# Taking the products of identity and identity out of two stages of a graph network kernel

## Chip, cores and metric

The kernel runs on one core of one Trainium2 chip. The metric is the device time of one execution in microseconds (us). Three runs of the kernel before gave 8383.39, 8387.61 and 8395.68 us; the median is 8387.61.

## What is computed

A residual network of four graph layers over N = 6250 nodes with 128 features and E = 106250 edges (sorted by destination, each node with one self-loop). Ahead of each layer stands a layer norm with a ReLU.

- Layer 0 is two GATv2 convolutions. For each edge, with 8 heads of 16 channels and then 1 head of 64:

```python
e = jax.nn.leaky_relu(xl[src] + xr[dst], NEG_SLOPE)      # 0.2
logits = jnp.einsum('ehc,hc->eh', e, att)
m = jax.ops.segment_max(logits, dst, num_segments=N)
ex = jnp.exp(logits - m[dst])
denom = jax.ops.segment_sum(ex, dst, num_segments=N)
alpha = ex / denom[dst]
msg = xl[src] * alpha[..., None]
out = jax.ops.segment_sum(msg, dst, num_segments=N)
```

- Layer 1 is one GCN convolution with a layer norm.
- Layer 2 takes two arrays of edge features:

```python
pos_e = x_feat[src] + edge_attr
v = jax.nn.gelu(pos_e @ W1.T + b1, approximate=False) * bases
aggr = jax.ops.segment_sum(v, dst, num_segments=n_nodes)
```

followed by two products with batch norms on the nodes.
- Layer 3 is three GCN convolutions.

## The kernel before, in words

The edges lie in 880 tiles of 128 edges; a group is GT = 4 tiles, so there are 220 groups. The program is written engine by engine with semaphores. `pipeline` (L112 to L128) runs a stage as a software pipeline: in step t it calls each piece of its list, in the order of the list, for group t - late, where late is the number beside the piece. What one engine does in a step is therefore the pieces that belong to it, in the list's order.

Two kinds of stage matter here. Both gather, for each edge, the row of its source node out of a table in HBM. `gather` (L1023 to L1036) issues four indirect DMAs a group on GpSimd (the profile's POOL); the ring has DEEP = 12 groups, and before it writes a slot again it waits for whoever emptied it.

**The logit stages** (`gat_logits`, L1742; run twice, for 8 heads and for 1, 220 steps each). Per group: `gather_rows` (POOL; it waits for the store `kept` of the group twelve back); `fetch_locals` and `fetch_keys` (DMAs on SyncE, the profile's SP); `copy_blocks` (ScalarE, ACT, L1797: the destination rows of the group's four blocks); `turned_hots` (VectorE, DVE, L1789: one-hot columns); `pick` (TensorE, PE): it waits until `leaky` of the group three back has emptied the PSUM tile `picked[slot]`, then multiplies identity by identity into each quarter of `picked[slot]` (L1806), then waits for `oht`, `blocks` and the gathered rows, and per tile adds two products in `picked` (L1812: destination rows by one-hots, with `start=True`; L1813: gathered rows by identity). `scale_down` (ACT, L1819) and `leaky` (DVE, L1825) make the leaky ReLU; `weigh` (PE, L1833) multiplies by the attention vector; `copy_logits` (ACT, L1839) puts the logits beside the gathered rows; `keep` (SP, L1929) stores both in HBM, which frees the ring's slot; `turn_logits` (PE, L1844), `copy_rows` (ACT, L1851) and `store_rows` (SP, L1939) store them once more, turned. `spread_weights` (PE, L1872, one product in every second step) and `twins` (DVE, L1889 and L1893) are there only in the first 160 and 140 steps of the two stages.

**The pair stage** (`pair_pass`, L1620, 220 groups, once). Per group: `gather_rows` (POOL; it waits for `sum_up` of the group eleven back); `fetch` (SP, L1656: four DMAs of edge features); `turn_attr` (PE, L1670: four transposes); `copy_attr` (ACT, L1677); `times_w` (PE, L1685: products into `pre`); `sum_up` (DVE, L1694: `pre` and gathered rows); `gelu` (ACT, L1698); `times_base` (DVE, L1704); `hots` (DVE, L1045); `products` (PE, L1718: one-hots by values, into `sums`); `occupy` (PE, L1644: four products of identity and identity into the PSUM tile `unread`); `add` (DVE, L1063).

Between these stages lie others that the diff doesn't touch: `edge_max` and the weighted sums of each GAT convolution (to about 2400 us and from 4100 to 4510 us), a pass of layer 1, and the three passes of layer 3 (from about 6850 us).

On TensorE a product of single-precision values of 128 by 128 shows as two MATMUL records and two LDWEIGHTS records.

Of the kernel before, what the change touches and what calls it, by code (L numbers as in the profile page):

```python
# [19 lines left out]
P = 128  # L20
# [6 lines left out]
GT = 4  # L27
# [79 lines left out]
def wait(eng, sem, value):  # L107

    if not (isinstance(value, int) and value <= 0):
        eng.wait_ge(sem, value)  # L110


def pipeline(nc, pieces):


    most = max(late for _, late in pieces)

    def step(turn, u):
        for piece, late in pieces:
            slot = (u - late) % RING  # L120
            own = turn + (u - late - slot) // RING
            q = own * RING + slot
            if isinstance(q, int) and not 0 <= q < GROUPS:
                continue
            piece(q, slot, own)

    for t in range(GROUPS + most):
        step(t // RING, t % RING)  # L128


def gnn(nc, A, out):
    S = Sems(nc)
    ve, ac, pe, po, sp = nc.vector, nc.scalar, nc.tensor, nc.gpsimd, nc.sync
    with ExitStack() as ctx:
        def sb(name, shape, dt=F32):
            return ctx.enter_context(nc.sbuf_tensor(name, shape, dt))
# [5 lines left out]
        ident = sb("ident", [P, P])  # L142
# [68 lines left out]
        def psum(stack, name, shape):  # L211
            named[0] += 1
            return stack.enter_context(nc.psum_tensor(f"{name}_{named[0]}", shape, F32))
# [812 lines left out]
        def gather(tab, rows, width, q, wait_for):  # L1026


            slot = q % DEEP
            wait_for()  # L1030
            settle(po, "pool")
            for j in range(GT):
                po.indirect_dma_start(rows[:, slot, j, 0:width], None, tab,  # L1033
                                      bass.IndirectOffsetOnAxis(ap=SRC[:, q * GT + j:q * GT + j + 1], axis=0)
                                      ).then_inc(S(f"gathered{slot}"), 16)

        def gathered(eng, q):
            eng.wait_ge(S(f"gathered{q % DEEP}"), 16 * GT * (q // DEEP + 1))
# [581 lines left out]
        def pair_pass(acc):  # L1620
# [10 lines left out]
            with ExitStack() as ps:  # L1631
                turned = [psum(ps, f"turned{i}", [P, GT, P]) for i in range(2)]
                pre = [psum(ps, f"pre{i}", [P, GT, P]) for i in range(2)]
                sums = [psum(ps, f"sums{i}", [P, GT, P]) for i in range(2)]
                unread = psum(ps, "unread", [P, P])
                adder = Adder(acc, sums, D, "v_free")

                def gather_rows(q, slot, turn):
                    gather(table, R, D, q, lambda: wait(po, S("summed"), q - DEEP + 1))

                def occupy(q, slot, turn):

                    for j in range(GT):
                        pe.matmul(unread[:, :], ident[:, :], ident[:, :], start=True, stop=True)  # L1644

                def fetch(q, slot, turn):
                    at = nc.values_load_multi_w_load_instructions(
# [78 lines left out]
                def load_ahead():  # L1726
                    for tile, name in ((wmat_l, "W2"), (wbias_l, "W3")):
                        sp.dma_start(tile[:, :], A["L2_gnn_" + name]).then_inc(S("for_norms"), 16)
                    for i, names in enumerate((("b2", "g1", "be1"), ("b3", "g2", "be2"))):
                        for j, name in enumerate(names):  # L1730
# [2 lines left out]

                load_ahead()
                pipeline(nc, [(gather_rows, 0), (fetch, 0), (turn_attr, 1), (copy_attr, 1),
                              (times_w, 2), (times_base, 3), (sum_up, 2), (gelu, 2), (hots, 2), (products, 3), (occupy, 3),
                              (add, 4)])
                ve.wait_ge(S("added"), GROUPS * GT)
                sp.wait_ge(S("for_norms"), 16 * 8)
# [2 lines left out]
        def gat_logits(tab, XR, H, C, half):  # L1742
# [25 lines left out]
            with ExitStack() as ps:  # L1768
                picked = [psum(ps, f"picked{i}", [P, GT * P]) for i in range(4)]
# [31 lines left out]
                def pick(q, slot, turn):  # L1801


                    wait(pe, S("leaky"), q - 3)
                    for j in range(GT):
                        pe.matmul(picked[slot][:, j * P:(j + 1) * P], ident[:, :], ident[:, :], start=True, stop=True)  # L1806
                    pe.wait_ge(S("oht"), q + 1)
                    pe.wait_ge(S("blocks"), q + 1)
                    gathered(pe, q)
                    for j in range(GT):  # L1810
                        z = picked[slot][0:W, j * P:(j + 1) * P]
                        pe.matmul(z, XRB[q % 3][:, j, :], OHT[:, slot, j, :], start=True, stop=False)  # L1812
                        m = pe.matmul(z, R[:, q % DEEP, j, :], ident[:, :], start=False, stop=True)  # L1813
                    m.then_inc(S("picked"), 1)
# [129 lines left out]
                if not half:  # L1944
                    places_in_adjacency()
                pipeline(nc, [(gather_rows, 0), (fetch_locals, 0), (fetch_keys, 0), (fill_one, 0), (copy_blocks, 0),
                              (turned_hots, 1), (pick, 1), (spread_weights, 2), (scale_down, 2), (leaky, 3), (twins, 2), (weigh, 4), (copy_logits, 4),
                              (turn_logits, 5), (copy_rows, 5), (keep, 5), (store_rows, 6)])

# [669 lines left out]
        def two_norms(rows, halves):  # L2619
# [12 lines left out]
            with ExitStack() as ps:  # L2632
# [132 lines left out]
                for c in range(CHUNKS):  # L2765
# [20 lines left out]
                   (A["L1_gnn_b"], D, [lambda: ve.tensor_tensor(Xn, Xn, wide(wbias_l[:, :]), ALU.add)]))  # L2786
        into_pair_pass()
        pair_pass(accn)
        begin()
        halves = st[2][:, 0:6 * NB].rearrange("p (b n) -> p b n", b=NB)  # L2790
# [36 lines left out]
```

## Time and profile before

| what | value |
|---|---|
| median of three runs | 8387.61 us |
| the profiled execution | 8393.41 us |
| its span, first to last instruction | 8391.6 us |
| TensorE (PE) busy | 6423.8 us, 77% |
| weight loads (PEld) busy | 5158.0 us, 61% |
| GpSimd (POOL) busy | 4675.1 us, 56% |
| VectorE (DVE) busy | 3743.8 us, 45% |
| ScalarE (ACT) busy | 2148.9 us, 26% |
| mean granted clock of TensorE | 0.827 |

The logit stages lie at about 165 to 1800 us and 2420 to 4066 us of the span, the pair stage at 5255 to 6731 us.

The rows below are of five views. The page's costliest groups and the tile view give instructions of one line together: busy time, mean length, idle time of the engine ahead of them and what ended most of it. The waits view gives for each engine and line what it waited for: us in total, times, longest. The windows view gives for a stretch of the span its length, then the busy time (and the number of records) of PE, PEld, DVE, ACT and POOL in this order, the granted clock (1.00 is 2.4 GHz, 0.50 is 1.2 GHz), the busy share of the DMA engines and the GB/s they moved. The timeline gives records in order of their start: start, length, engine, line, operation, tiles, number of records put together, and in brackets the engine's idle time ahead and what ended it. "issue" there means that the engine waited for nothing that the profile shows.

### The profile page before, as it was taken

The numbers are of one execution on the slowest core, as the hardware profiler recorded it, in microseconds if no ns is written. First come the engines' busy times: TensorE is split into PE (matmuls) and PEld (weight loads), VectorE is DVE, ScalarE is ACT, GpSimd is POOL, SyncE is SP. The second block draws the span as 40 slices with busy tenths as digits, with TensorE's granted clock in tenths as the row PEclk, the third lists the DMA queues.
The fourth block names the chain that finished last, engine by engine and source line by source line (L and its number), as shares of the span: only waits on it lengthen the run. The fifth ranks groups of instructions, "written<-read, shape, count | busy, mean of one in ns | idle before, by whom it ended". The sixth has DMA issues, their size and how long they took to land. (4 is left out here: it accounts for less than half of the span.)

```text
span 8391.6 us, 123422 instructions
## 1 busy us (share of the span) xinstructions
PE 6423.8 (77%) x35774; PEld 5158.0 (61%) x35774; DVE 3743.8 (45%) x12987; ACT 2148.9 (26%) x6981; POOL 4675.1 (56%) x4391
## 2 busy tenths in 40 slices
PE   2787888746757888888786887476666788988898
PEld 2676777645645666766575887466666644544445
DVE  5334343148953444311588335344444553333333
ACT  3222222228941222222597002111111130000000
POOL 2455555568875555555687552566666526366363
PEclk8677777868967777777898899677777789999999
DMA  5566654357742333322454664444444547877777
GB/s 197 168 190 202 202 173 124 106 91 147 143 61 66 75 76 75 71 59 58 62 76 58 236 217 160 117 121 121 121 121 121 121 148 258 275 243 262 245 263 244
DMA packets 904056, 1232.21 MB, mean 147 GB/s; under 512 B 230601, under 2 KB 640861, under 8 KB 890407
## 3 DMA queue, kind: packets, MB, share of 16 engines
q1 hardware_dynamic: 607544, 887.00, 33.3%
q0 software_dynamic: 207392, 219.55, 14.6%
q10 hardware_dynamic: 88428, 117.57, 4.1%
q8 instruction: 295, 4.83, 0.2%
q14 instruction: 397, 3.25, 0.1%
HBM read 987.45 MB, written 237.38 MB: 146 GB/s over the span
## 5 line engine op out<-in xcount | busy, mean ns | idle before, releaser
L1033 POOL DMA_INDIRECT ACC<-table,TABS x1760 | 1686.6, 958 | 1539.7 <-DMA kept<-ACC 924.3
L1348 POOL DMA_INDIRECT BUF<-table,TABS x840 | 795.7, 947 | 813.2 <-DMA table<-ACC 260.1
L1033 POOL DMA_INDIRECT BUF<-table,TABS x880 | 869.0, 988 | 620.7 <-DVE BUF L1694 309.8
L1114 POOL DMA_INDIRECT adjacency<-TABS x600 | 1021.5, 1702 | 262.9 <-issue 230.0
L1889 DVE SCALAR_TENSOR_TENSOR BUF<-BUF,TABS,wspread 128x128 bf16<-128x128 f32 (+1 forms) x600 | 325.8, 543 | 1340.4 <-issue 1167.9
L1813 PE MATMUL picked<-ident,ACC 128*128 128x128 f32 (+1 forms) x3520 | 836.2, 324 | 62.1 <-issue 61.0
L1806 PE MATMUL picked<-ident 128*128 128x128 f32 x3520 | 689.7, 344 | 157.5 <-issue 142.2
L1806 PEld LDWEIGHTS picked<-ident 128*128 128x128 f32 x3520 | 567.1, 238 | 298.5 <-issue 294.6
L2181 PE MATMUL asum<-BUF 128*128 128x144 f32 x3520 | 553.4, 302 | 171.0 <-DVE BUF L2159 130.4
L1812 PE MATMUL picked<-G,OH 128*128 128x128 f32 (+1 forms) x2352 | 573.1, 331 | 144.8 <-DVE G L1789 85.4
L1813 PEld LDWEIGHTS picked<-ident,ACC 128*128 128x128 f32 (+1 forms) x3520 | 622.4, 206 | 77.0 <-issue 76.1
L1833 PEld LDWEIGHTS lcol<-attT,BUF 128*128 128x128 f32 (+1 forms) x3520 | 486.1, 212 | 224.6 <-issue 218.8
L1839 ACT ACTIVATE ACC<-lcol 128x32 f32<-128x32 f32 (+1 forms) x440 | 81.7, 186 | 2113.3 <-DMA G<-kept 705.4
L2181 PEld LDWEIGHTS asum<-BUF 128*128 128x128 f32 x3520 | 469.5, 195 | 202.1 <-issue 195.1
L1718 PE MATMUL sums<-BUF,OH 128*128 128x128 f32 x1760 | 335.4, 351 | 329.1 <-DVE BUF L1704 311.4
L2127 ACT ACTIVATE BUF<-iota_row,TABS 128x128 f32<-128x128 f32 x1760 | 558.2, 388 | 69.0 <-PEq L89 69.0
L1833 PE MATMUL lcol<-attT,BUF 128*128 128x8 f32 (+1 forms) x3520 | 507.4, 266 | 63.0 <-ACT BUF L1851 38.6
L1825 DVE TENSOR_TENSOR BUF<-BUF,picked 128x512 f32<-128x512 f32 (+1 forms) x440 | 298.7, 679 | 516.3 <-ACT BUF L1819 369.3
L1812 PEld LDWEIGHTS picked<-G,OH 128*128 128x128 f32 (+1 forms) x2352 | 403.3, 206 | 194.5 <-DVE G L1789 97.6
L1718 PEld LDWEIGHTS sums<-BUF,OH 128*128 128x128 f32 x1760 | 297.6, 255 | 348.7 <-issue 348.7
L1063 DVE TENSOR_TENSOR ACC<-ACC,asum 128x144 f32 (+1 forms) x1760 | 463.0, 263 | 87.6 <-issue 13.5
L1262 PE MATMUL sums<-ACC,BUF 128*128 128x128 f32 x3332 | 437.3, 291 | 83.2 <-issue 45.2
(406 smaller groups left out, 11328.8 us busy)
## 6 DMA issues: line engine op xcount, KB each, us to landing
TABS<-adjacency SPq DMA_DIRECT2D x272, 512.0 KB
BUF<-in_edge_pair SPq DMA_DIRECT2D x880, 128.0 KB
BUF<-adjacency SPq DMA_DIRECT2D x102, 1024.0 KB
BUF<-adjacency SPq DMA_DIRECT2D x204, 512.0 KB
adjacency<-zeros ACTq DMA_DIRECT2D x44, 1792.0 KB
G<-adjacency SPq DMA_DIRECT2D x136, 512.0 KB
kept<-ACC SPq DMA_DIRECT2D x220, 272.0 KB
G<-kept SPq DMA_DIRECT2D x220, 272.0 KB
```

The costliest lines, as they stand in the source:

```text
L1033: po.indirect_dma_start(rows[:, slot, j, 0:width], None, tab, bass.IndirectOffsetOnAxis(ap=SRC[:, q * GT + j:q * GT + j + 1], axis=0)).the ...
L1063: ve.tensor_tensor(at, at, self.from_[:, j, 0:self.width], ALU.add).then_inc(S("added"), 1)
L1114: po.indirect_dma_start(adj_flat, bass.IndirectOffsetOnAxis(ap=PLACE[:, k:k + 1], axis=0), TOTAL[:, k:k + 1], None, compute_op=ALU.add).th ...
L1262: m = pe.matmul(sums[:, j, 0:P], RA[n % len(RA)][:, (i * w + j) * P:(i * w + j + 1) * P], xw[:, b + i, :], start=b + i == 0, stop=b + i == ...
L1348: po.indirect_dma_start(R[:, q % deep_ring, j, :], None, table, bass.IndirectOffsetOnAxis(ap=SRC[:, k:k + 1], axis=0)).then_inc(S(f"gather ...
L1718: m = pe.matmul(sums[h][:, j, :], OH[:, h, j, :], V[:, q % 3, j, :], start=True, stop=True)
L1806: pe.matmul(picked[slot][:, j * P:(j + 1) * P], ident[:, :], ident[:, :], start=True, stop=True)
L1812: pe.matmul(z, XRB[q % 3][:, j, :], OHT[:, slot, j, :], start=True, stop=False)
L1813: m = pe.matmul(z, R[:, q % DEEP, j, :], ident[:, :], start=False, stop=True)
L1833: m = pe.matmul(lcol[slot % 2][:, j * H:(j + 1) * H], Z[:, q % 3, j * P:(j + 1) * P], attT[0:W, 0:H], start=True, stop=True)
L2127: ac.activation(HOT[:, slot, j, :], iota_row[:, :], ACT.Abs, scale=-1.0, bias=LOCAL[:, bass.ds(q * GT + j, 1)]).then_inc(S("gap"), 1)
L2181: m = pe.matmul(sums[slot % 2][:, j, 0:WIDE], HOT[:, slot, j, :], RHS[:, slot, j, :], start=True, stop=True)
```

## The change

The two runs of products whose result is overwritten or never read are taken out: `occupy` with its tile `unread` and its place in the pair stage's list, and the loop over L1806 in `pick`. All waits and semaphores stay, and so does the order of everything else.

```diff
@@ -1632,16 +1632,10 @@
                 sums = [psum(ps, f"sums{i}", [P, GT, P]) for i in range(2)]
-                unread = psum(ps, "unread", [P, P])
                 adder = Adder(acc, sums, D, "v_free")
...
-                def occupy(q, slot, turn):
-
-                    for j in range(GT):
-                        pe.matmul(unread[:, :], ident[:, :], ident[:, :], start=True, stop=True)
-
@@ -1733,7 +1727,7 @@
-                              (times_w, 2), (times_base, 3), (sum_up, 2), (gelu, 2), (hots, 2), (products, 3), (occupy, 3),
+                              (times_w, 2), (times_base, 3), (sum_up, 2), (gelu, 2), (hots, 2), (products, 3),
@@ -1802,8 +1796,6 @@
                     wait(pe, S("leaky"), q - 3)
-                    for j in range(GT):
-                        pe.matmul(picked[slot][:, j * P:(j + 1) * P], ident[:, :], ident[:, :], start=True, stop=True)
                     pe.wait_ge(S("oht"), q + 1)
                     pe.wait_ge(S("blocks"), q + 1)
                     gathered(pe, q)
```

## Rows read from the trace of the kernel before

**Rows 1.** The page's costliest groups: TensorE's records of L1806.

```profile
L1806 PE MATMUL picked<-ident 128*128 128x128 f32 x3520 | 689.7, 344 | 157.5 <-issue 142.2
```

**Rows 2.** The tile view of `unread`: durations in ns (least, median, most), first and last start.

```profile
L1644 PE MATMUL unread<-ident x1760: 274/275/421, 5283.3 to 6729.7; 128*128 128x128 f32 x196
```

**Rows 3.** The waits of POOL, whole span: us in total, times, longest.

```profile
POOL ACC L1033 <- DMA kept<-ACC: 924.3, 213, 22.0
...
POOL BUF L1033 <- DVE BUF L1694: 309.8, 103, 10.4
```

**Rows 4.** The windows view: both logit stages, early and late, and the weighted sums.

```profile
200.00:1400.00 1200.00, 967.39 (x5572) 825.89 (x5573) 472.83 (x1605) 288.41 (x1111) 613.62 (x646) 0.75 0.58 179
1450.00:1750.00 300.00, 229.55 (x1463) 206.55 (x1463) 50.46 (x86) 77.03 (x301) 163.26 (x172) 0.81 0.44 103
2600.00:3500.00 900.00, 779.64 (x4448) 625.21 (x4447) 371.86 (x1274) 201.25 (x889) 496.64 (x510) 0.79 0.33 76
3600.00:3950.00 350.00, 287.83 (x1755) 239.99 (x1754) 60.80 (x103) 81.82 (x364) 192.38 (x203) 0.79 0.26 59
4100.00:4450.00 350.00, 287.65 (x1867) 249.61 (x1867) 289.66 (x1680) 344.39 (x1125) 289.21 (x185) 0.98 0.51 76
```

**Rows 5.** The timeline of TensorE in the tail of the first logit stage.

```profile
1771.70 1.16 PE L1806 MATMUL picked<-ident 128*128 128x128 f32 x8
1772.70 0.39 PE L1812 MATMUL picked<-G,OH 128*128 128x128 f32 x2
...
1775.71 1.16 PE L1806 MATMUL picked<-ident 128*128 128x128 f32 x8
```

**Rows 6.** The timeline of a stretch of the first logit stage, several engines.

```profile
1510.24 0.38 PE L1806 MATMUL picked<-ident 128*128 128x128 f32 x1
...
1511.67 0.27 PE L1806 MATMUL picked<-ident 128*128 128x128 f32 x1 [1.04 <-issue]
...
1521.08 0.20 ACT L1839 ACTIVATE ACC<-lcol 128x32 f32<-128x32 f32 x1 [10.60 <-remote]
...
1524.20 0.94 POOL L1033 DMA_INDIRECT ACC<-table,TABS  x1 [5.86 <-DMA kept<-ACC]
```

**Rows 7.** The windows view of L1872 (`wspread`) alone: TensorE, weight loads, clock, DMA.

```profile
200.00:1400.00 1200.00, 96.53 (x158) 24.88 (x158) 0.75 0.58 179
...
2600.00:3500.00 900.00, 77.59 (x126) 20.12 (x126) 0.79 0.33 76
```

**Rows 8.** The timeline of the head of the pair stage (SPq is SyncE's sequencer).

```profile
5256.22 0.95 POOL L1033 DMA_INDIRECT BUF<-table,TABS  x1 [0.31 <-issue]
...
5259.51 59.39 SPq L1656 DMA_DIRECT2D BUF<-in_edge_pair  x20
```

**Rows 9.** The timeline inside the pair stage: even `sum_up`, a removed run, a gather.

```profile
5883.60 0.69 DVE L1694 TENSOR_TENSOR BUF<-pre,BUF 128x512 f32<-128x512 f32 x1 [5.98 <-DMA BUF<-adjacency]
...
5896.66 0.69 DVE L1694 TENSOR_TENSOR BUF<-pre,BUF 128x512 f32<-128x512 f32 x1 [6.02 <-DMA BUF<-adjacency]
...
5902.16 1.82 PE L1644 MATMUL unread<-ident 128*128 128x128 f32 x8
...
5907.87 0.95 POOL L1033 DMA_INDIRECT BUF<-table,TABS  x1 [0.30 <-issue]
```

**Rows 10.** The windows view of three neighbouring stretches of the first logit stage.

```profile
1502.00:1514.20 12.20, 9.16 (x73) 8.16 (x73) 3.48 (x6) 4.22 (x17) 8.12 (x9) 1.00 0.50 147
1514.20:1524.40 10.20, 6.17 (x24) 5.39 (x24) 0.69 (x1) 1.74 (x7) 3.43 (x5) 0.50 0.22 65
1524.45:1534.60 10.15, 8.33 (x63) 7.10 (x62) 1.67 (x3) 1.86 (x7) 7.32 (x8) 1.00 0.42 104
```

**Rows 11.** The timeline of TensorE: single runs of the first logit stage.

```profile
1369.69 2.07 PE L1872 MATMUL wspread<-BUF,ones 1*128 1x512 f32 x2
...
1382.65 1.12 PE L1872 MATMUL wspread<-BUF,ones 1*128 1x512 f32 x2
...
1538.69 2.08 PE L1806 MATMUL picked<-ident 128*128 128x128 f32 x8
```

## The prediction

> **What bounds the kernel now.** I read the costliest groups of the page first. The products that go are a real load: in the logit stages 689.7 us of busy TensorE [rows 1], in the pair stage 1760 records of 275 ns at the high clock [rows 2]. But the engine with the longest waits is POOL, so the second view is its waits: the gathers of the logit stages waited 924.3 us, in 213 pieces, for the store `kept` of a group twelve back, and those of the pair stage 309.8 us, in 103 pieces, for `sum_up` of a group eleven back [rows 3]. POOL has a floor of its own: a gather of 0.95 us and 0.30 us until the next begins [rows 8, 9]; four of them make 5.0 us a group.
>
> The third view is the table by stage [rows 4]. POOL's count there, divided by four, is the number of groups, and the stretch divided by that number is the pitch, the time of one group. Logits of the first layer: 1200 / 161.5 = 7.43 us early, 300 / 43 = 6.98 late; of the second: 900 / 127.5 = 7.06 early, 350 / 50.75 = 6.90 late. All are above 5.0, and the rest, about 2.1 us, is what the 213 waits make: 924.3 / 213 = 4.34 us each, 440 / 213 = 2.07 groups to one wait.
>
> The fourth view, the timeline, says what ends these waits. Where no gathers are left (the tail of layer 1), TensorE does one step in 4.01 us, the eight records of the change being 1.16 of it [rows 5]. While POOL gathers without a stop it is different: TensorE gets out one record every 1 to 2 us, idle by "issue", that is, waiting for nothing the profile shows; and ScalarE's copy of the logits comes after 10.60 us of idling, when POOL itself has stopped (for 5.86 us, until `kept` landed) [rows 6]. That this is POOL's doing and not TensorE's shows at the head of the pair stage, where TensorE has nearly nothing to do: there twenty small DMA issues of SyncE take 59.39 us beside back-to-back gathers [rows 8]. So a logit cycle has two parts: gathers that choke the other engines, and a pause in which these catch up until `kept` lets POOL go on. Only what shortens the catching up shortens the cycle.
>
> **The change part by part.** No wait, no semaphore and no queue moves; two things leave TensorE's queue.
>
> Pair stage, 4 products (8 records) a group. The cycle is two groups: `sum_up` of even groups starts at 5883.60 and at 5896.66, 13.06 us apart [rows 9], of which eight gathers are 10.0 us and the pause 309.8 / 103 = 3.0 us [rows 3]. The pause ends with `sum_up` of the cycle's first group, whose products `pre` stand ahead of the removed ones. In this cycle the clock was low when the removed run began at 5902.16 and took 1.82 us [rows 9]. Without it, and with the clock low throughout, what follows for the second group (transposes, four records, 0.9 us; `pre` and `sums`, eight records each of the same form, 1.82 us each) ends by 5906.7, while POOL is still gathering until 5908.8 [rows 9]. So the removal changes nothing that POOL waits for: 0 us, and the cover is its 10 us of gathers. Bounds: 110 cycles x 0.9 us (half of 1.82) = -100 if half a run per cycle came forward after all; and if the clock stays low in the tail, where no gathers cover it, 11 groups x 0.9 = +10. I take 0, to which the 13 us made of POOL's own terms are nearest.
>
> Logit tails: some 11 steps in each of two stages after the last gather, TensorE-bound at 4.01 us; a run of the removed records holds up the next records by 1772.70 - 1771.70 = 1.00 us [rows 5]. 11 x 1.00 x 2 = -22 us, the second layer's tail taken to be like the first's (an estimate).
>
> Logit steady part, 440 - 2 x 23 = 394 groups. Bounds: zero, if all of the run lies in the choked part, and the whole run. Per group it is 689.7 / 440 = 1.57 us of busy TensorE [rows 1]. How much of a microsecond of TensorE work turns into pitch is shown by something the kernel itself leaves out: `wspread` is there only in the early part of each stage, 96.53 / 161.5 = 0.60 us a group in layer 1 and 77.59 / 127.5 = 0.61 in layer 2 [rows 7]; where it ends, the pitch falls by 0.45 and by 0.16 us [rows 4]. That is 0.75 and 0.26 us per us, with granted clocks of 0.75 early against 0.81 late, and 0.79 against 0.79. VectorE's `twins` end there too, and in layer 1 the DMA share falls from 0.58 to 0.44, so both overstate, layer 1's more. I take the lower: 1.57 x 0.26 = 0.41 us a group, 394 x 0.41 = **-162 us**. Upper end: 1.57 x 0.75 x 394 = -464. In terms of waits, -0.41 is 4.34 x (1/2.07 - 1/2.57): POOL would stop every 2.57 groups and wait some 760 us instead of 924.
>
> Sum: 0 - 22 - 162 = -184 from this execution's own time, 8393.4 (the span of 8391.6 and 1.8 around it): 8209. The median of the runs is 5.8 below that execution, so **8204**.
>
> **What speaks against it: the clock.** The granted clock of the logit stages is 0.75 to 0.81, a mix of 1.2 and 2.4 GHz [rows 4]. It falls in a choked stretch and is back after a dense one: 12 us with 73 records at 1.00, the next 10 us with 24 records at 0.50, the 10 us after these at 1.00 [rows 10]. At the low level the removed run takes 2.08 us against 1.16, and `wspread` 2.07 against 1.12 [rows 5, 11]. The removed records are 4 of the 17 products of a step, and among its densest. By the Trainium skill, page "TensorE: Matmul & The Clock Gate", section "Part 1: The HAM clock gate", the throttled state is the default, and activity releases it; by that rule a step with fewer products may leave the engine slow. The trace bears it out in one direction (the clock falls where records are sparse) and not in the other: the late parts, without `wspread`, hold 0.81 and 0.79, and the weighted sums from 4100, without any such products, 0.98 [rows 4].
>
> What it would cost, from rows: without the run a step takes 4.01 - 1.00 = 3.0 us at the high clock and, by the ratio 2.07 / 1.12, 5.55 at the low one. `wspread` comes every second group, half of 1.12 or of 2.07 more: 3.56 and 6.59. TensorE is now busy 967.4 / 161.5 = 5.99 us a group in layer 1 and 779.6 / 127.5 = 6.11 in layer 2, early [rows 4]; the other 1.44 and 0.95 us of the pitch are loss. With that loss kept, today's 5.99 is reached again at 3.56 + 0.80 x 3.03: 80% of the steps at the low clock, a granted clock of 0.56 over the time. My forecast (5.58) stands at 0.61; an unchanged 0.75 would make the step 4.62 and the pitch 1.37 less.
>
> **Rivals.**
> - *The clock stays low* (slower). All steps at 1.2 GHz and the whole loss kept: 6.59 + 1.44 = 8.03 and 6.59 + 0.95 = 7.54 in the early parts, +0.60 and +0.48, over some 300 groups +162; late 5.55 + 1.64 = 7.19 and 5.55 + 1.23 = 6.78, +0.21 and -0.12, over 94 groups +4; in the tails 22 x 1.54 = +34. Together +200, 8588. A slower step hides part of the loss; with half of this sum 8488, which I take. It decides below a granted clock of about 0.56. For: the sparse stretches at 0.50. Against: once POOL pauses, a step without the run has no gaps [rows 5]. Chance 0.24.
> - *Nothing beyond the tails*: the logit cycle, like the pair's, is gathers and choke, and the run lies in time that TensorE had anyway (between its records stand gaps of 1.04 us of "issue" [rows 6]). 8366 to 8388, about 8370. For: the pair stage's cycle. Against: `wspread`. Chance 0.14.
> - *The clock holds and the whole run is on the path*: 0.8 to 1.37 us a group, -315 and -540 with -22 for the tails: 8051 to 7826. For: layer 1's 0.75 us per us. Against: layer 2's 0.26. Chance 0.16.
> - *The change does not do what it says*: somebody needs these products. `picked` is written again with `start=True` right behind, `unread` by nothing else, and no semaphore hangs on either. Then 8388. Chance 0.04.
>
> **How the numbers follow.** The forecast, 8110 to 8300, has 0.42. The range leaves out the part of the third rival below 8000 (0.09) and the upper half of the first (0.11, above 8490): 8000 to 8490. Faster by over 0.2% (17 us, about what a measurement of this kernel can tell from no change): 0.42 + 0.16 + 0.05 of the tail case = 0.63; within it 0.09 + 0.04 = 0.13; slower 0.24.
>
> **What would show it.** The records of L1806 and L1644 are gone. Right: POOL's total for `kept` falls to some 760 us, in fewer pieces; the pitch of the four logit stretches is 0.3 to 0.5 us lower at a granted clock of 0.6 to 0.75; `sum_up` of even pair groups still comes every 13 us; the logit tails run at 3.0 us a step. Wrong: a granted clock under 0.56 in the logit stretches (first rival); waits that stay at 4.3 us and 2.07 groups (second); a pair cycle that leaves 13 us either way, since I hold that stage to be covered by POOL alone.

## The result and the profile after

The changed kernel takes 8255.7 us (median of 8 runs, 8232.73 to 8269.42), beside 8388.11 us of the kernel before in the same series: a ratio of 0.984, 95% interval 0.9826 to 0.9855, so 134 us or 1.6% faster. The profiled execution has a span of 8259.1 us, 132.5 less than that of before.

First the stages. The timeline gives the first gather of each stage and the last `leaky` or `sum_up` that follows it (after the change the lines behind the two edits are numbered 6 or 8 lower: L1817 is `leaky`, L1688 is `sum_up`).

```profile
160.49 0.96 POOL L1033 DMA_INDIRECT ACC<-table,TABS  x1 [71.68 <-issue]
...
1729.28 0.95 POOL L1033 DMA_INDIRECT ACC<-table,TABS  x1 [0.30 <-issue]
...
1765.01 0.69 DVE L1817 TENSOR_TENSOR BUF<-BUF,picked 128x512 f32<-128x512 f32 x1 [2.42 <-ACT BUF L1811]
...
2459.19 1.02 POOL L1033 DMA_INDIRECT ACC<-table,TABS  x1 [4.43 <-issue]
...
3989.85 0.68 DVE L1817 TENSOR_TENSOR BUF<-BUF,picked 64x512 f32<-64x512 f32 x1 [2.50 <-ACT BUF L1811]
...
5165.70 0.95 POOL L1033 DMA_INDIRECT BUF<-table,TABS  x1 [63.39 <-POOLq L244]
...
6592.16 0.68 DVE L1688 TENSOR_TENSOR BUF<-pre,BUF 128x512 f32<-128x512 f32 x1
```

| stretch | before, us | after, us | difference |
|---|---|---|---|
| logits of layer 1 | 1628.6 | 1604.5 | -24.1 |
| logits of layer 2 | 1578.4 | 1530.7 | -47.7 |
| stages between these and the pair stage | 1195.5 | 1175.9 | -19.6 |
| pair stage | 1469.3 | 1426.5 | -42.8 |

(In the kernel before the marks stand at 160.06, 1788.61, 2481.03, 4059.42, 5254.96 and 6724.24.) The third line is not touched by the change. The same stretch took 1178 to 1188 us in the profiles of all the twelve experiments below, of whatever kernel, so most of those 19.6 us belong to the one execution of before. Logit and pair stages share the rest, and the pair stage has more of it than the prediction gave it, which was nothing.

POOL's waits after, us in total, times, longest (to [rows 3]):

```profile
POOL ACC L1033 <- DMA kept<-ACC: 845.2, 194, 17.5
...
POOL BUF L1033 <- DVE BUF L1688: 227.9, 80, 9.7
```

Then the windows view of the logit stages, with columns as in [rows 4]:

```profile
200.00:1400.00 1200.00, 886.01 (x4382) 738.16 (x4382) 476.11 (x1610) 292.96 (x1132) 624.58 (x657) 0.68 0.59 181
1450.00:1700.00 250.00, 180.12 (x942) 158.29 (x942) 42.41 (x73) 66.81 (x258) 138.75 (x147) 0.68 0.40 106
2600.00:3450.00 850.00, 646.69 (x3257) 524.08 (x3256) 350.36 (x1200) 192.38 (x847) 470.66 (x485) 0.67 0.33 76
3550.00:3900.00 350.00, 249.12 (x1354) 199.82 (x1353) 61.30 (x105) 83.99 (x371) 196.28 (x208) 0.68 0.27 60
```

The pitches are 1200 / 164.25 = 7.31, 250 / 36.75 = 6.80, 850 / 121.25 = 7.01 and 350 / 52 = 6.73 us, against 7.43, 6.98, 7.06 and 6.90: 0.05 to 0.18 lower, and not 0.41. The granted clock has fallen from 0.75 to 0.81 to 0.68. TensorE's busy time per group fell as it should, in layer 1 from 5.99 to 886.01 / 164.25 = 5.39 us; what grew is the rest of the pitch, from 1.44 to 1.92 us.

In the tail of layer 1 a step now takes 3.11 us at the high clock and 5.79 at the low one, where 3.0 and 5.55 had been worked out. The tail does not begin with such steps: behind the last gather POOL goes on with other indirect DMAs (L1114), one right behind the other, and until some 1738 us TensorE gets out single records with idle "issue" between them. Then comes a step at the low clock, from 1741.39. Timeline of the tail:

```profile
1730.53 1.63 POOL L1114 DMA_INDIRECT adjacency<-TABS  x1 [0.30 <-issue]
...
1734.85 0.37 PE L1804 MATMUL picked<-G,OH 128*128 128x128 f32 x1 [1.06 <-issue]
...
1736.98 0.37 PE L1804 MATMUL picked<-G,OH 128*128 128x128 f32 x1 [0.62 <-issue]
...
1741.39 0.80 PE L1804 MATMUL picked<-G,OH 128*128 128x128 f32 x2
...
1747.18 0.80 PE L1804 MATMUL picked<-G,ACC 128*128 128x128 f32 x2
...
1751.68 0.49 PE L1804 MATMUL picked<-G,OH 128*128 128x128 f32 x2
...
1754.80 0.49 PE L1804 MATMUL picked<-G,OH 128*128 128x128 f32 x2
```

### The profile page after: what moved, and what is told of

It reads as the page before. It is cut to its first block and busy times, and to the rows that moved or that the text cites. A ratio compares the mean times of both kernels' runs of the same rounds, so it can differ in the third digit from the quotient of the medians.

```text
span 8259.1 us, 113294 instructions
## 1 busy us (share of the span) xinstructions
PE 5898.4 (71%) x30494; PEld 4678.0 (57%) x30494; DVE 3744.4 (45%) x12987; ACT 2154.4 (26%) x6981; POOL 4671.5 (57%) x4391
## 5 line engine op out<-in xcount | busy, mean ns | idle before, releaser
L1033 POOL DMA_INDIRECT ACC<-table,TABS x1760 | 1684.8, 957 | 1467.6 <-DMA kept<-ACC 845.2
L1114 POOL DMA_INDIRECT adjacency<-TABS x600 | 1023.3, 1705 | 264.0 <-issue 232.3
L1805 PE MATMUL picked<-ident,ACC 128*128 128x128 f32 (+1 forms) x3520 | 951.1, 361 | 124.9 <-issue 124.1
L1804 PE MATMUL picked<-G,OH 128*128 128x128 f32 (+1 forms) x2352 | 666.5, 374 | 359.9 <-issue 321.4
L1805 PEld LDWEIGHTS picked<-ident,ACC 128*128 128x128 f32 (+1 forms) x3520 | 721.1, 235 | 150.6 <-issue 150.5
L1825 PEld LDWEIGHTS lcol<-attT,BUF 128*128 128x128 f32 (+1 forms) x3520 | 571.9, 245 | 340.2 <-issue 330.5
L1712 PE MATMUL sums<-BUF,OH 128*128 128x128 f32 x1760 | 359.5, 370 | 521.5 <-DVE BUF L1698 485.9
L1804 PEld LDWEIGHTS picked<-G,OH 128*128 128x128 f32 (+1 forms) x2352 | 463.8, 233 | 458.0 <-issue 455.1
L1825 PE MATMUL lcol<-attT,BUF 128*128 128x8 f32 (+1 forms) x3520 | 589.3, 290 | 158.9 <-ACT BUF L1843 126.5
L1712 PEld LDWEIGHTS sums<-BUF,OH 128*128 128x128 f32 x1760 | 321.9, 274 | 548.8 <-issue 548.6
L1817 DVE TENSOR_TENSOR BUF<-BUF,picked 128x512 f32<-128x512 f32 (+1 forms) x440 | 298.3, 678 | 490.4 <-ACT BUF L1811 378.9
L1804 PE MATMUL picked<-G,ACC 128*128 128x128 f32 (+1 forms) x1168 | 334.2, 378 | 232.5 <-issue 155.2
L1262 PEld LDWEIGHTS sums<-ACC,BUF 128*128 128x128 f32 x3332 | 413.3, 204 | 85.0 <-issue 69.9
```

The costliest lines, as they stand in the source:

```text
L1114: po.indirect_dma_start(adj_flat, bass.IndirectOffsetOnAxis(ap=PLACE[:, k:k + 1], axis=0), TOTAL[:, k:k + 1], None, compute_op=ALU.add).th ...
L1262: m = pe.matmul(sums[:, j, 0:P], RA[n % len(RA)][:, (i * w + j) * P:(i * w + j + 1) * P], xw[:, b + i, :], start=b + i == 0, stop=b + i == ...
L1712: m = pe.matmul(sums[h][:, j, :], OH[:, h, j, :], V[:, q % 3, j, :], start=True, stop=True)
L1825: m = pe.matmul(lcol[slot % 2][:, j * H:(j + 1) * H], Z[:, q % 3, j * P:(j + 1) * P], attT[0:W, 0:H], start=True, stop=True)
```

## Each part alone

**Only the logit stages' products taken out.**

```diff
                     wait(pe, S("leaky"), q - 3)
-                    for j in range(GT):
-                        pe.matmul(picked[slot][:, j * P:(j + 1) * P], ident[:, :], ident[:, :], start=True, stop=True)
```

> Only the products ahead of pick are taken out; the pair stage keeps its own. In the trace of the changed kernel the logit stages end 24 us and 49 us earlier, the pair stage 43 us, and an untouched pass between them 19 us. Theory 1 (each stage gains by its own products): 8388 - 72 to -90, so 8298 to 8316. Theory 2 (the logit stages alone carry the gain, as predicted, and the pair stage's 43 us are chance): 8245 to 8265.

Measured: ratio 0.9883 (0.9864 to 0.9902), so -98 us of 8388. The pair stage keeps its pitch: 612 gathers in the 1000 us from 5400, as before.

**Only the pair stage's products taken out** (`occupy` and `unread`, as in the diff of the change).

> Only the pair stage's products are taken out; the logit stages keep theirs. Theory 1: 8388 - 43, so 8335 to 8350, with a pair pitch of 6.32 us as after. Theory 2 (pair stage covered by the gathers): 8388 within 10.

Measured: ratio 0.9941 (0.9922 to 0.996), -49 us. The gain of the pair stage is real: both parts together make -147, and with intervals of about 16 us each that agrees with the -134 of the whole change. Windows view of the pair stage, of the kernel before and of this one:

```profile
5400.00:6400.00 1000.00, 694.46 (x4273) 654.46 (x4273) 473.81 (x1535) 180.13 (x307) 605.28 (x612) 0.77 0.43 121
```

```profile
5400.00:6400.00 1000.00, 574.24 (x3171) 548.21 (x3169) 492.40 (x1584) 188.47 (x317) 622.18 (x635) 0.72 0.44 126
```

1000 / 153 = 6.54 us a group became 1000 / 158.75 = 6.30, and that at a clock lower by 0.05.

## Where the pair stage's gain comes from

The prediction followed the removed run to the end of the cycle's second group and stopped there. (POOL's gather of group q waits until q - 11 groups are summed up, so for `sum_up` of the group twelve back, and not eleven as said above.) The rows that come next, in the kernel before, are these (timeline, the end of the cycle of [rows 9]):

```profile
5906.04 1.06 PE L1644 MATMUL unread<-ident 128*128 128x128 f32 x8
...
5906.93 0.60 PE L1670 MATMUL turned<-ident,BUF 128*128 128x128 f32 x4
5907.58 0.60 ACT L1677 ACTIVATE BUF<-turned 128x512 f32<-128x512 f32 x1 [6.09 <-PE turned L1670]
...
5908.23 1.23 PE L1685 MATMUL pre<-wmat,BUF 128*128 128x128 f32 x6 [0.70 <-issue]
5910.43 0.48 PE L1685 MATMUL pre<-wmat,BUF 128*128 128x128 f32 x2 [0.96 <-issue]
5910.49 0.69 DVE L1694 TENSOR_TENSOR BUF<-pre,BUF 128x512 f32<-128x512 f32 x1 [6.78 <-DMA BUF<-adjacency]
5911.10 0.86 DVE L1045 TENSOR_SCALAR OH<-iota_row,TABS 128x128 f32<-128x128 f32 x4
```

The run stands in TensorE's queue ahead of the transposes and of `pre` of the next cycle, whose `sum_up` ends POOL's pause. They come out while POOL is gathering: `pre` begins at 5908.23, 0.36 us after the cycle's last gather (5907.87 [rows 9]), in two pieces with idle "issue" before each. After the change (timeline of a cycle of the changed kernel) the same chain gets out earlier, `pre` 0.55 us ahead of the last gather, and in one piece:

```profile
5819.52 0.69 DVE L1688 TENSOR_TENSOR BUF<-pre,BUF 128x512 f32<-128x512 f32 x1 [5.98 <-DMA BUF<-adjacency]
...
5829.18 0.60 PE L1664 MATMUL turned<-ident,BUF 128*128 128x128 f32 x4
5829.62 1.06 PE L1679 MATMUL pre<-wmat,BUF 128*128 128x128 f32 x8
5830.17 0.95 POOL L1033 DMA_INDIRECT BUF<-table,TABS  x1 [0.30 <-issue]
5831.06 0.69 DVE L1688 TENSOR_TENSOR BUF<-pre,BUF 128x512 f32<-128x512 f32 x1 [4.50 <-PE pre L1679]
...
5832.53 0.95 POOL L1033 DMA_INDIRECT BUF<-table,TABS  x1 [1.41 <-DVE BUF L1688]
```

This cycle is 11.54 us long and not 13.06, and its pause 1.41 us. It is one of the better ones. Before the change the stage repeats itself: of the 90 cycles that begin with the even groups 20 to 198, all take 12.9 to 13.9 us. After it they take 9.4 to 15.8 us, 53 of them less than 12.8 and 23 more than 15; the mean falls from 13.10 to 12.64. POOL's 103 waits for `sum_up` have become 80, 309.8 us 227.9. To test the place against the time of the run, one more kernel keeps the pair stage's products and moves them in TensorE's queue, ahead of `products`, where TensorE waits for VectorE (the logit stages' are out).

```diff
-                              (times_w, 2), (times_base, 3), (sum_up, 2), (gelu, 2), (hots, 2), (products, 3), (occupy, 3),
+                              (times_w, 2), (occupy, 3), (times_base, 3), (sum_up, 2), (gelu, 2), (hots, 2), (products, 3),
```

> The logit stages without their products, as in the changed kernel; the pair stage keeps its four products a group, but ahead of `products` (L1718), where TensorE waits for VectorE 107 times and 311.4 us in the trace of the kernel before, not behind it. No wait moves. If the pair stage's run costs only because it stands between `products` and the next transposes, which end the pause, then here it lies in that wait: ratio to the kernel before 0.983 to 0.986 as with the change, or better if the higher clock (0.76 in the pair stage against 0.73) counts. If it costs its TensorE time wherever it stands: 0.988 to 0.990, as with the logit products alone taken out.

Measured: ratio 0.9856 (0.983 to 0.9881). By the whole time it lies in the first of the two ranges, and the interval reaches the second too. The stage itself says more: its windows row has 627 gathers, 6.38 us a group, where the run behind `products` has 6.54 and no run 6.30.

```profile
5400.00:6400.00 1000.00, 721.91 (x4379) 663.86 (x4378) 488.38 (x1567) 187.01 (x314) 611.58 (x627) 0.77 0.44 124
```

So about two thirds of the gain (0.16 of 0.24 us) come from the place alone, with all the products still there. From the first gather to the last `sum_up` the stage takes 1466.0 us with the run behind `products` (in the kernel without the logit products), 1435.7 with the run moved, and 1417.4 without it (in the kernel without the pair products), which gives the same share.

## What the clock gives back in the logit stages

Two kernels put something in the place of the removed run (the pair part stays out). The first has as many records with 8 columns in place of 128, the second one product of 512 columns. No output depends on either.

```diff
+                    for j in range(GT):
+                        pe.matmul(picked[slot][:, j * P:j * P + 8], ident[:, :], ident[:, 0:8], start=True, stop=True)
```

> The changed kernel, but with four products of identity and 8 columns ahead of pick where the kernel before had 128 columns: as many records, a sixteenth of the columns. Nobody reads them. If the kernel before was paid back by the clock for its run, this one has the cost and not the clock: granted clock 0.65 to 0.70 in the logit stages and slower than with the full run, 8380 to 8450. If the clock counts for nothing there, it is at most as slow as the pair part alone: 8300 to 8345.

Measured: ratio 1.0174 (1.0155 to 1.0193): slower than the kernel before, by 146 us, and by 195 us (1.0174 - 0.9941) than the kernel with the full run and without the pair part. The range was set too low, the direction is the one of the theory. Windows of this kernel, early parts of the logit stages:

```profile
200.00:1400.00 1200.00, 1131.11 (x5189) 978.07 (x5189) 438.95 (x1500) 271.93 (x1034) 575.29 (x603) 0.58 0.56 172
2600.00:3500.00 900.00, 842.53 (x3826) 696.64 (x3826) 320.92 (x1103) 175.87 (x761) 438.54 (x460) 0.58 0.26 66
```

The clock is 0.58 against 0.75 and 0.79 with the full run [rows 4], the pitches 1200 / 150.75 = 7.96 and 900 / 115 = 7.83 against 7.43 and 7.06. So the products that nobody reads did pay for a part of themselves: 0.53 us a group for 0.17 of clock in layer 1, 0.77 for 0.21 in layer 2. The change itself lost 0.07 and 0.12 of clock. At these rates, taken as even (an estimate), that is 0.22 and 0.44 us a group, some 145 us over the 440, against the 98 us that were gained. No run takes the products out and keeps the clock, so these 145 us are not measured by themselves. The rule of the Trainium skill that the prediction weighed (page "TensorE: Matmul & The Clock Gate", section "Part 1: The HAM clock gate": throttled by default, released by activity) is borne out by the 0.68 after the change and the 0.58 here. The longer time that the first rival expected of a low clock did not come with the change: the run's cost was larger than its pay.

```diff
+                    pe.matmul(picked[slot][:, :], ident[:, :], beyond[:, :, :].rearrange("p t e -> p (t e)"), start=True, stop=True)
```

> The changed kernel, but with one product of identity and 512 columns ahead of pick where the kernel before had four of 128 (the same columns through TensorE, two matmul records instead of eight). Nobody reads it. If what the run cost was its columns (time at either clock), the time is that of the pair part alone, about 8345, and the granted clock of the logit stages comes back to 0.75 to 0.79. If it cost by its records, each of which comes out late while POOL gathers, most of the gain stays and the held clock adds to it: 8200 to 8250.

Measured: ratio 0.9878 (0.9856 to 0.9899). This is 53 us better than four products (0.9941) and 32 us worse than none (0.984), with the clock back at 0.76 and 0.80 in the same two stretches. Neither case as written holds. At about the same clock, two records in place of eight are worth 53 us, so the records are a part of the cost. The 32 us that are left are two records and the 512 columns, less what the higher clock gives back; no run tells these apart. A filler in two records keeps the clock and is still no gain over none.

**The run twice** in the kernel before (`range(GT)` made `range(2 * GT)`, each quarter of `picked` written twice).

> The kernel before with the run ahead of pick twice (eight products a group). If a run costs 94 us net as its removal gave: 8388 + 94, about 8460 to 8490. If most of a first run's cost was paid back by the clock and a second run finds the clock no longer to be raised, more: 8490 to 8600. Granted clock in the logit stages 0.80 to 0.90.

Measured: ratio 1.0107 (1.0074 to 1.0141), +90 us at a clock of 0.82 and 0.87. Adding a run costs about what taking it out brought.

## The cause behind it: gathers without a break

How deep the choke goes can be counted in the timeline of the kernel before, from 200 to 1400 us. In the first 7.5 us after POOL begins to gather without a pause, TensorE begins 5.8 records a us; from 7.5 to 10 us it is 2.6, and from 10 to 15 us 0.8. SyncE's DMA issues fall likewise, from 1.6 a us in the first 5 us to 0.4 and then 0.1. If only the catching up after a choke counts, a kernel that doesn't choke should be indifferent to the run. In the next kernels POOL fills a tile that nobody reads behind the four gathers of each group, as a break:

```diff
+        pause = sb("pause", [P, 1400])
...
                     gather(tab, R, W, q, lambda: wait(po, S(f"kept{q % DEEP}"), 16 * (q // DEEP)))
+                    wait(po, S("paused"), q)
+                    po.memset(pause[:, :], 0.0).then_inc(S("paused"), 1)
```

With 600 columns:

> The changed kernel, with one fill of 128x600 values on GpSimd behind the four gathers of each logit group (nobody reads it; by the fill of 128x6272 in 5.3 us in the trace of the kernel before, about 0.6 us each). If back-to-back gathers choke the other engines and a break lets them catch up, POOL's waits for kept shrink by more than the fills add (440 x 0.6 = 264 us) and the time falls: 8150 to 8230. If the waits have another cause, the fills come on top or lie in the waits: 8255 to 8450.

With 1400 columns:

> The same with a fill of 128x1400, about 1.3 us. If gathers choke: the other engines keep up with one group of gathers and one break, pitch 5.0 + 1.3 to 1.5 = 6.3 to 6.5 us instead of 6.9 to 7.2, 7950 to 8050, and nearly no waits for kept. Otherwise 8255 to 8700.

With 1400 columns in the kernel before, all products of identity in place:

> The kernel before with the same long fill: all products of identity still there. If the removed run costs only by being late while gathers choke, this one is above the same kernel without the run by the pair part alone, 45 to 60 us. If it costs its TensorE time wherever it stands, by 130 us or more. If, with the gathers paced, the held clock is worth more than the run costs, by under 40.

Measured: 0.9713 (0.9684 to 0.9742) with the short fill, 0.9432 (0.941 to 0.9455) with the long one, 0.9504 (0.9482 to 0.9527) with the long one in the kernel before. More work on POOL makes the kernel before 5.0% faster, and the changed one 5.7% faster than the kernel before. POOL's groups of the run with the long fill in the changed kernel (line, shape, count, busy, mean ns, idle before):

```profile
L1034 POOL DMA_INDIRECT ACC<-table,TABS x1760 | 1676.6, 953 | 551.5 <-issue 551.5
...
L1773 POOL MEMSET pause<- 128x1400 f32 x440 | 564.6, 1283 | 0.2
```

The waits for `kept` (845.2 us after the change) are gone altogether; 564.6 us of fills stand in their place and the pitch is POOL's own, 6.15 us. The gathers alone in the windows of the two kernels with the long fill, without and with the products of identity (POOL busy, clock, DMA):

```profile
200.00:1400.00 1200.00, 741.07 (x780) 0.68 0.66 201
2400.00:3400.00 1000.00, 618.58 (x648) 0.68 0.34 80
```

```profile
200.00:1400.00 1200.00, 740.52 (x779) 0.81 0.66 201
2400.00:3400.00 1000.00, 619.20 (x645) 0.84 0.34 80
```

780 and 779, 648 and 645 gathers: the run of the logit stages costs nothing here, at a clock of 0.68 as at 0.81. TensorE gets out 4.4 and 5.7 records a us in the first of these windows (5235 and 6789 in 1200 us); the second has the products of the kernel before, and is about what that kernel reaches in its first 7.5 us of gathers. Of the 60 us between the two kernels (0.0072; 55 between the medians) 45 lie in the pair stage, which was not paced: 1454.0 and 1408.6 us in the two profiles. So where POOL's own pace sets the pitch, the run has next to no price as TensorE work. That its 98 us in the kernel before were its effect on how soon the engines catch up between chokes agrees with this, but is not shown by itself.

**Breaks in the pair stage too**, by the same two lines behind its `gather`: first 1400 columns in the logit stages and 1000 in the pair stage, then 1000 and 600, then 1400 and 1000 in the kernel before.

> The changed kernel with a fill behind each group's gathers in the logit stages (128x1400, as in the run with the long fill alone) and in the pair stage too (128x1000). If gathers choke the pair stage in the same way, its pitch falls from 6.25 us to 5.0 + 0.8 = 5.8 us with no waits for sum_up, 220 x 0.45 = 99 us below the run with the long fill alone: a ratio to the kernel before of 0.930 to 0.935. If its pause is only VectorE's and TensorE's own chain, the fills come on top: 0.943 or more.

> The same with shorter fills: 128x1000 in the logit stages, 128x600 in the pair stage. If the engines still keep up, pitches of 5.8 and 5.45 us: 440 x 0.36 + 220 x 0.8 = 334 us below the run with the long fill alone, a ratio of 0.90. If the choke comes back when the break gets short, as the run with 128x600 showed (waits of 471 us), waits for kept and sum_up appear again and the ratio is 0.92 to 0.96.

> The run with both fills (128x1400, 128x1000), but with all products of identity of the kernel before. If the removed run costs anything only where gathers choke, this is within 15 us of the run with both fills that lacks the products. If the pair stage's run costs TensorE time of its own, 45 us or more above it.

Measured: 0.9348 (0.9323 to 0.9373), 0.9592 (0.9564 to 0.962) and 0.9442 (0.9419 to 0.9466). The first is the fastest kernel of this study: 7830.35 us, 541 below the kernel before beside it. Its pair stage has 652 gathers in 1000 us, 6.13 us a group where 5.8 was expected; in that window POOL still waits 50.8 us for `sum_up`, 0.31 us a group. The second shows that the break has a size: with fills of 1000 and 600 columns the waits for `kept` are back (276.0 us in 120 pieces) and the kernel is 207 us slower than with the longer ones. The third does not follow my theory: with the breaks the products cost 79 us (0.0094; 74 between the medians), and not under 15. The pair stage then has 626 gathers in 1000 us (6.39), so its run costs 0.26 us a group with the breaks, and 0.24 without. It stands in the chain that ends POOL's wait even where the choke is less; POOL's waits for `sum_up` are 115.4 us with the run and 56.6 without. In the two profiles 51 us of the difference lie in the pair stage and 23 in the logit stages, where waits of 24.3 us for `kept` are left with the run and none without. There the run of the logit stages did cost something, against nothing in the pair of kernels with the long fill alone; why the two pairs differ stays open.

## Why the prediction was right, and where not

The forecast was 8204 in a range of 8000 to 8490 and a 0.63 for faster; it is 8255.7. The sign, the bound (POOL's gathers and what they do to the others) and the falling clock were right. The sum of -184 came out at -134, but that it is so near is partly luck: the logit stages were to bring all of the 184 and brought 98, and the 49 of the pair stage, which was held at nothing, made up more than half of what was missing. The terms are as follows.

- **"So the removal changes nothing that POOL waits for: 0 us"** (pair stage) failed. It was -49 us, half of the lower bound of -100 beside it. The step counted what stands behind the run up to the end of one group and took "while POOL is still gathering" for cover. But the run also held up the transposes and `pre` of the next cycle, whose `sum_up` ends POOL's wait, and the 10 us of gathers don't cover that chain: moving the run alone gave 0.16 of the 0.24 us a group. That the choke is what makes the delay dear is argued from the rows and not shown, as the run costs 0.26 us a group with breaks too. The prediction's own sign of being wrong, a pair cycle that leaves 13 us, has come: the mean is 12.64 us, and the cycles are no longer alike.
- **Logit tails, -22**: a step fell to 3.11 us at the high clock as worked out, but the prediction took the tail for a row of such steps. POOL's indirect DMAs don't end with the gathers: after the change TensorE was held up beside those of L1114, and the steps that followed began at the low clock. From the last gather to the last `leaky` layer 1 took 35.7 us after the change (1765.01 - 1729.28) against 27.9 (1788.61 - 1760.73), and layer 2 25.0 against 30.3. The sum of the two tails is 58.2 and 71.8 us in the profiles with the run (before, and with the pair products alone taken out), and 60.7, 76.5 and 52.7 in those without it (after, with the logit products alone taken out, and with the pair run moved). No gain can be seen there.
- **Logit steady part, -162**: the mechanism held, the size was off. The logit products together were worth -98 (72 in the stage table of the two profiles), and the pitch fell by 0.05 to 0.18 us and not by 0.41. The rate of 0.26 us per us was read from `wspread` in layer 2, where the clock did not fall; here it fell to 0.68. By the estimate above the rate itself was not too high: 98 us gained and some 145 given back make 243.
- **"with that loss kept"**: the step came to 5.39 us (5.58 was the forecast's), but the loss grew from 1.44 to 1.92 us, and in layer 2 from 0.95 to 7.01 - 646.69 / 121.25 = 1.68. So most of what TensorE saved became idle time. POOL stopped 194 times and not 213, one wait for 440 / 194 = 2.27 groups (2.57 was the forecast's, with a total of 760 us and not 845), each as long as before (845.2 / 194 = 4.36 us): a longer batch of gathers, then a wait as long.
- **The rivals**: the clock stayed above 0.56, where the slower case was to begin. Its mechanism is there all the same: with thin records in place of the run the clock fell to 0.58 and the time rose by 1.7%. "Nothing beyond the tails" falls with the 98 us, for the tails gave nothing. That the change does what it says is seen in the records, which are gone.

## What to carry to other kernels

Fillers that keep TensorE's clock up are to be priced by their records and by who stands behind them in the queue, and tried in a slot where TensorE waits anyway; here no kernel was faster with them than without. Where an engine's rows show idle "issue" in every stage with gathers, look at what POOL issues back to back: breaks on POOL took 467 us off the kernel before (8371.41 to 7904.02), 3.5 times the whole change, and 541 together with it. An engine that is "busy meanwhile" is cover only if the work under it runs at its normal speed.

## What the runs showed of the hardware

- Indirect DMAs that POOL issues back to back slow the other engines down: TensorE went from 5.8 records a us to 0.8 after 10 us without a pause, with the DMA engines at a share of only 0.22 in such a stretch [rows 10]. A fill of 1.28 us behind every four gathers removed the waits for `kept` that came of it (none without the products, 1.4 and 24.3 us in the two kernels with them); with 1000 columns 276.0 us of them were left in the logit stages, with 600 columns 471.1. What is held up inside the chip stays open: no run here tells the issue of instructions from the path that semaphores take.
- Records with 8 columns in place of 128 were not much of a saving for TensorE: their shortest is 169 ns where the full one's is 274 [rows 2], but their median is 361, at a granted clock of 0.58 in the early parts. The tile view:

```profile
L1800 PE MATMUL picked<-ident x3520: 169/361/383, 160.0 to 4255.2; 128*128 128x8 f32 x196
```
